# The order of the score products on TensorE in the eight-head layers: two by two

**Trace summary.** The page is one execution under the profiler, slowest core; times in us unless marked ns, Lnnn a source line. Parts: engine busy times, 40 slices in busy tenths (PEclk is TensorE's granted clock), DMA queues, the critical chain, the costliest instruction groups (busy, mean ns, idle before and its releaser), DMA issues. The chain is left out here.

```text
span 4159.9 us, 100826 instructions
## 1 busy us (share of the span) xinstructions
PE 3869.6 (93%) x39024; PEld 3363.6 (81%) x39024; DVE 3103.1 (75%) x6318; ACT 2741.0 (66%) x5174; POOL 1528.9 (37%) x1251
## 2 busy tenths in 40 slices
PE   4999999999996798969999999997799999999997
PEld 3788888888885687859899898986688888888886
DVE  3887888888885676636666666665588888888887
ACT  3999999999995222223333333332689989998997
POOL 3334234234320211136666666663232132133121
PEclk9999999999998899989999999998899999999998
DMA  4323323423321111133333333332433233333330
GB/s 116 86 70 100 98 70 100 103 70 96 94 57 45 46 41 42 42 101 98 92 103 97 93 97 93 98 92 71 118 96 99 77 102 102 81 101 94 85 81 27
DMA packets 193548, 351.18 MB, mean 84 GB/s; under 512 B 29872, under 2 KB 135088, under 8 KB 193072
## 3 DMA queue, kind: packets, MB, share of 16 engines
q1 hardware_dynamic: 193072, 344.71, 30.2%
HBM read 202.00 MB, written 41.94 MB: 59 GB/s over the span
## 5 line engine op out<-in xcount | busy, mean ns | idle before, releaser
L782 DVE CUSTOM_DVE_ANT_0 l_probs<-l_scores,l_penalty 128x1024 f32<-128x1024 f32 x1024 | 1238.6, 1218 | 73.6 <-PE l_turned L637 39.3
L928 ACT ACTIVATE l_probs<-l_probs,l_row_min 128x1024 f32<-128x1024 f32 x1024 | 1189.1, 1161 | 72.4 <-DVE l_row_min L782 68.0
L637 PE MATMUL l_turned<-l_ident,l_probs 128*128 128x128 f32 x8192 | 1085.8, 275 | 23.0 <-ACT l_probs_t L753 19.5
L637 PEld LDWEIGHTS l_turned<-l_ident,l_probs 128*128 128x128 f32 x8192 | 919.4, 141 | 195.7 <-issue 122.5
L753 ACT COPY l_probs_t<-l_turned 128x512 f32<-128x512 f32 x1536 | 850.2, 591 | 53.7 <-PE l_turned L637 53.0
L616 PE MATMUL l_scores<-l_k_stack,l_q_stack 96*128 96x512 f32 x2048 | 700.3, 429 | 50.0 <-DVE l_row_min L782 28.1
L1415 POOL TENSOR_SCALAR l_penalty<-l_adj 128x1024 f32<-128x1024 int32 x128 | 467.4, 3651 | 291.1 <-DVE l_row_min L1584 283.1
L656 PE MATMUL l_summed<-l_probs_t,l_values 128*32 128x128 f32 x16384 | 500.3, 274 | 1.5 <-ACT l_probs_t L753 1.5
L753 DVE COPY l_probs_t<-l_turned 128x512 f32<-128x512 f32 x512 | 352.2, 688 | 186.9 <-PE l_turned L637 183.4
L1545 ACT ACTIVATE l_probs<-l_probs,l_row_min 128x1024 f32<-128x1024 f32 x128 | 147.4, 1152 | 495.6 <-DVE l_row_min L1584 495.6
L656 PEld LDWEIGHTS l_summed<-l_probs_t,l_values 128*32 128x32 f32 x16384 | 431.6, 110 | 44.4 <-issue 42.4
(11 more groups left out here) (207 smaller groups left out, 7828.2 us busy)
## 6 DMA issues: line engine op xcount, KB each, us to landing
l_penalty<-adj SPq DMA_DIRECT2D x128, 512.0 KB, 3.6
l_adj<-adj SPq DMA_DIRECT2D x128, 512.0 KB, 3.8
l_k_stack<-l_part_high SPq DMA_DIRECT2D x256, 128.0 KB, 2.4
l_q_stack<-l_part_high SPq DMA_DIRECT2D x256, 128.0 KB, 2.4
l_k_stack<-l_part_low SPq DMA_DIRECT2D x128, 128.0 KB, 2.4
l_q_stack<-l_part_low SPq DMA_DIRECT2D x128, 128.0 KB, 2.4
l_x_in<-after SPq DMA_DIRECT2D x16, 1024.0 KB, 7.1
after<-l_result SPq DMA_DIRECT2D x128, 128.0 KB, 3.7
```

What stands on the lines that cost most here:

```text
L637: op = nc.tensor.transpose(turned[half % 2][:, j * P:(j + 1) * P], probs[:, item % RING, k * P:(k + 1) * P], ident[:])
L782: nc.vector.tensor_tensor_reduce(out=probs[:, item % RING, :], in0=scores[item % 2][:], in1=penalty[:, tile, :], scale=1.0, scalar=3.0e38, ...
L928: nc.scalar.activation(probs[:, item % RING, :], probs[:, item % RING, :], ACT.Exp, bias=row_min[:, head:head + 1], scale=-1.0, accum_out= ...
```

**Old kernel.**

| what | value |
|---|---|
| median of 3 runs | 4161.85 us (4157.12 to 4164.53) |
| the profiled execution: its time | 4161.74 us |
| the profiled execution: its span | 4159.9 us |
| granted TensorE clock, mean of the span | 0.975 |
| PE busy | 3869.6 us (93%) |
| VectorE (DVE) busy | 3103.1 us (75%) |
| ScalarE (ACT) busy | 2741.0 us (66%) |
| GpSimd (POOL) busy | 1528.9 us (37%) |

**Reference program.**

```python
q = (x @ Wq + bq).reshape(b, n, H, HD)          # b 8, n 1024, H 8, HD 32
k = (x @ Wk + bk).reshape(b, n, H, HD)
v = (x @ Wv + bv).reshape(b, n, H, HD)
scores = jnp.einsum('bnhd,bmhd->bhnm', q, k) * scale
scores = jnp.where(mask, jnp.float32(-jnp.inf), scores)
attn = jax.nn.softmax(scores, axis=-1)
h = jnp.einsum('bhnm,bmhd->bnhd', attn, v).reshape(b, n, d)
h = h @ Wo + bo
...
```

**Modification.** In the loop of TensorE's passes the scores of items 4 and 5 (counted from the pass's first item) are now issued one right after the other, ahead of the transposes of halves 4 and 5; the scores of items 6 and 7 follow one right after the other behind the transposes of halves 6 and 7, and ahead of the side work. The transposes of halves 4 to 7 stand in one row. No other engine's order changes, nor any buffer.

```diff
                     side_work(second_work(p))
                     turn(half + 2)
                     turn(half + 3)
+                    factor(output_tile(p + 1))
                     score(item + 4)
-                    factor(output_tile(p + 1))
+                    score(item + 5)
+                    output(output_tile(p))
                     turn(half + 4)
                     turn(half + 5)
-                    score(item + 5)
-                    output(output_tile(p))
-                    score(item + 6)
                     turn(half + 6)
                     turn(half + 7)
+                    score(item + 6)
+                    score(item + 7)
                     side_work(first_work(p + 1))
-                    score(item + 7)
```

**Forecast.** The prediction took TensorE to bound the kernel where the change acts, with ScalarE behind it. 128 us of waits, less 25 saved, plus about 10 for ScalarE's delays made 113 us: 4275 us, range 4185 to 4360 us.

**Outcome.** Change in run time: +1.8%.

| | before | after |
|---|---|---|
| median | 4161.61 us (4157.12 to 4164.53) | 4238.13 us (4234.93 to 4239.31) |
| ratio to before | | 1.0184 (95% interval 1.0166 to 1.0201) |
| span of the profiled execution | 4159.9 us | 4237.5 us |
| transposes of layer 0, first to last start | 1222.6 us | 1250.5 us |
| transposes of layer 3, first to last start | 1175.3 us | 1221.7 us |

The kernel became 76.5 us slower. Of the 77.6 us between the two spans, 27.9 us lie in layer 0, 46.4 us in layer 3 and 3.3 us in all the rest, by the first and last start of L637's matmuls in each layer. The number of instructions is the same.

A forecast was written before the change was run, and what follows sets the result against it.

The forecast's parts named there:

- TensorE is full where the change acts, so a wait put into it adds to the span: TensorE, busy 497.85 of 500 us in layer 3 and 481.81 in layer 0: an added wait lengthens the span almost whole.
- The wait: Halves 6 and 7 wait for ScalarE's copies of halves 4 and 5: 0.4 to 0.6 us a pass, 128 us over 256.
- The refund: Score weights' waits for the row minimum, 78.7 us in the kernel: 20 to 30 us of them saved at item 6's scores.
- Fewer switches between transposes and scores: In TensorE's passes, fewer changes between transposes and scores may save a few us more.
- ScalarE pushed beyond its 8% of spare time: TensorE's new waits also push ScalarE, which has only 8% to spare: its delays add about 10 us.
- The sum: Whole kernel: 128 us lost, 25 us given back, about 10 us added for ScalarE's delays, 113 us slower in all.
- The rival: Copies mostly in time, wait under 0.1 us a pass, two thirds of 78.7 us saved: about 4135 us; chance of faster 0.09.

**Why the prediction was right about the direction and too high in size.**

The main cause of the 76.5 us is that the eight-head loop now issues the transposes of halves 4 to 7 in one row on two PSUM banks. TensorE waits there for ScalarE's copy of half 4: 113.7 us of such waits in place of 19.5 us in the profile's idle time, and 133 us by the starts of the transposes, of which other places gave 56 us back. With both pairs of scores kept and the row broken by the output projection or the side work, the kernel took 4182.5 us and that wait was 21.0 us; with the row kept and the scores issued one by one (item 4's ahead of halves 2 and 3), it took 4288.9 us.

- **TensorE is full where the change acts, so a wait put into it adds to the span.** Right. In a 500 us stretch of layer 3 its busy time fell from 497.85 to 481.10 us, and its busy time over the kernel did not change (3869.6 and 3868.1 us), so the 77.6 us of span are idle time. Layer 0, where TensorE was busy for 481.81 us of 500, lost 27.9 us and layer 3 lost 46.4 us; the prediction had said that in layer 0 part of the wait would fall onto idle time that was there already.
- **The wait: 0.4 to 0.6 us a pass, half 6 for the first copy and half 7 for the second.** Right in place, kind and size. Half 6 begins 0.93 us behind half 5, where half 5 begins 0.44 us behind half 4: 0.49 us a pass, and 133 us over 256 passes against the forecast 128. Half 7's share is hardly there (0.46 us behind half 6): once half 6 has waited, ScalarE finishes the second copy as TensorE finishes half 6. The profile's idle time shows only 94 us of added waits for the same thing.
- **The refund: 20 to 30 us of the waits for the row minimum.** This is the term that was mis-sized, and the reason why 113 us were too many. Those waits of the score weights fell from 78.7 to 13.9 us, 65 us in place of 25. I had counted on item 7's scores waiting in item 6's stead; but the row of transposes is itself long enough for VectorE to finish.
- **Fewer switches between transposes and scores, a few us saved.** Not seen. By the starts in the changed kernel, scores follow scores after 0.55 us and transposes follow transposes after 0.44 us, while scores follow transposes after 0.36 us and transposes follow scores after 0.46 us. Two of a kind in a row take 0.99 us where the alternation takes 0.82.
- **ScalarE pushed beyond its 8% of spare time, 10 us more.** Hardly seen. ScalarE got emptier (458.54 to 443.45 us in 500): it waited for transposes 93 us more than before. In 33 passes half 6 came 1.15 us behind half 5 and not 0.93, as ScalarE was still at an exponential when half 4 was there; that is 7 us, and they are within the 133.
- **The sum.** By starts the row cost 133 us and the kernel lost 76.5 us, so all else gave back 56 us net, where the prediction had 15 (25 back and 10 lost again). The idle time of the matmul side splits the same total otherwise: 94 us more for the copies, 27 less for the minimum (28.1 to 1.4) and 8 more for the `side` bank (10.7 to 18.7) make 75 us. It leaves out what is drawn as busy while the engine waits.
- **The rival, most copies done in time and the refund winning, 4135 us.** Its condition was not met: half 6 had to wait for its copy in every pass. Its price is not borne out either. With both pairs in place and the copies mostly in time (21.0 us of waits) the kernel took 4182.5 us. The 4134.1 us, against 4159.4 us of the kernel before on the same chip, came from another order, with the scores paired only in some passes; that it lies so near to 4135 is chance.

The other reading, that the pairing starves VectorE, was refuted by its own sign: with the row broken VectorE waited 190.9 us for scores, more than the 75.0 us of the changed kernel, and the kernel was 56 us faster. Pairs are not free everywhere, though. With the front pair alone the kernel took 4190.3 us, 28 us above before, with the wait for the copies unchanged at 17.8 us. Of these, 24.8 us lie in the passes with a factor and no output, where this order (as the changed one) puts the factor ahead of item 4's scores, so that the minimum of item 4, and with it item 6's scores and the next pass's first transposes, come later. That is read from the starts; no run moved the factor alone, so its share in the 76.5 us stays open.

The Trainium skill, "Perfetto Trace Analysis", section "Matmuls", says that independent groups of matmuls should rotate through PSUM banks so that the evacuation of one overlaps the next group's matmuls. This kernel's trace agrees, and here it takes more than rotation: with two banks a group of four transposes (0.44 us by the starts) is shorter than its copy (0.59 us), so something else must stand between, 0.49 us of it in the changed kernel. The Trainium skill, "Perfetto Trace Analysis", section "Optimization Strategy", says that the same gap coming back on the engine that should be full can mean that SBUF or PSUM buffers are too few. The trace agrees with the sign, a gap of 0.33 us in pass after pass. The cure here was another order on the same two banks, 104 us between the changed kernel (4238.1 us) and the best order (4134.1 us); a third bank was not tried.

**What to carry to other kernels.**

When a fixed order is changed on a full engine, list for every instruction what had been standing between it and the one that frees its buffer; a work item that "moves out" was also the time in which a copy got done. Compare the time of that filler with the time of the copy, both by starts in the timeline: in the changed kernel half 6 began 0.93 us behind half 5 at the earliest, and the transposes of half 5 themselves fill 0.44 us of it. Then measure by kind of pass rather than over the whole kernel: the same order gained 27 us in one kind and lost 51 us in the other, and choosing by kind gave 25 us where either order alone gave none.

**What the runs showed that I had not expected.**

- The idle time that a profile puts before a matmul understates what the wait costs. The bracket said 0.33 us, the distances of the starts said 0.49 us (0.93 in place of 0.44), since the matmuls ahead are drawn as busy to their modelled end.
- The engine that a profile names for a wait need not be the one that ended it. Of the waits of the transposes' weights, 167.6 us were put down to the exponential in the slowest order, but the transposes began 0.71 us after it and 0.14 us after the copy that stood behind it on ScalarE.
- An engine can wait more and the kernel run faster: VectorE's wait for scores was 32.4 us before, 75.0 us in the changed kernel and 190.9 us in a kernel that was 56 us faster than that.
- The two halves of the change do not add up to the whole: the front pair alone cost 28 us (4190.3 us), the rear pair alone 7 us (4169.6 us), both together 76.5 us. Only together do they leave nothing between halves 5 and 6; the 28 us of the front pair are another loss, in the passes with a factor.
